# GRU input products of two steps by twenty-one chunk products instead of twenty-two, with outputs read as snapshots of one accumulating bank

**Trace summary.** How to read it: one execution, slowest core, us unless ns; L and a number is a source line. 1 busy time by engine, 2 the same in 40 slices (tenths; PEclk the granted TensorE clock), 3 DMA queues, 4 the chain that set the end, 5 groups by cost and what they waited for, 6 DMA issues and landing times.

```text
span 1055.7 us, 13183 instructions
## 1 busy us (share of the span) xinstructions
PE 1041.9 (99%) x4442; PEld 834.6 (79%) x4442; DVE 567.8 (54%) x1263; ACT 487.1 (46%) x1100; POOL 269.1 (25%) x271
## 2 busy tenths in 40 slices
PE   9899999999999999999999999999999999999997
PEld 6678888888888888888888888888888888888885
DVE  6855454454554554554554645545545546455454
ACT  7454344454444553444544445534445444445342
POOL 2432312322223323123222133231233221332310
PEclk9999999999999999999999999999999999999999
DMA  8010100101101101001011011011011010110100
GB/s 300 20 41 20 41 31 29 40 22 38 40 20 40 40 20 40 34 25 40 29 31 40 20 40 40 20 40 37 22 40 32 27 40 20 40 40 20 40 30 21
DMA packets 22341, 40.82 MB, mean 39 GB/s; under 512 B 2349, under 2 KB 2605, under 8 KB 22329
## 3 DMA queue, kind: packets, MB, share of 16 engines
q1 hardware_dynamic: 22184, 40.40, 11.5%
q10 hardware_dynamic: 144, 0.26, 0.1%
HBM read 23.88 MB, written 16.78 MB: 39 GB/s over the span
## 4 chain that ended last, share of the span: by engine, by line
PE 93%; DVE 2%; DMA 1%; ACT 1%; SPq 1%; issue 1%; POOL 0%; DVEq 0%; ACTq 0%; POOLq 0%
PE ps_a L260 24%; PE ps_hn L260 16%; PE ps_in L260 16%; PE ps_c L260 12%; PE ps_b L260 12%; PE ps_d L260 8%; PE ps_f L260 4%; DMA raw<-w_ih 1%; ACT hT L427 1%; DMA raw<-w_hh 1%; DVE raw L643 0%; DVE scratch L716 0%; SPq L215 0%; DVE wr_lo L640 0%; SPq L222 0%
## 5 line engine op out<-in xcount | busy, mean ns | idle before, releaser
L564 POOL TENSOR_TENSOR x_lo<-x_raw,x_hi 128x512 fp32r<-128x512 f32 x64 | 84.7, 1323 | 456.6 <-ACT x_hi L427 456.6
L694 DVE TENSOR_TENSOR scratch<-scratch,ps_hn 128x512 f32<-128x512 f32 x64 | 43.9, 686 | 290.5 <-PE ps_hn L260 289.7
L427 ACT ACTIVATE hT<-hT_blocks 32x128 f32<-32x128 f32 x441 | 135.4, 307 | 60.1 <-DVE hT_blocks L647 55.7
L564 POOL TENSOR_TENSOR s_lo<-s_raw,s_hi 128x512 fp32r<-128x512 f32 x62 | 91.5, 1476 | 224.2 <-ACT s_hi L427 224.2
L655 DVE COPY hT<-hT_blocks 32x128 f32<-32x128 f32 x567 | 123.2, 217 | 8.9
L260 PE MATMUL ps_in<-wn_hi,x_hi 128*128 128x512 f32 x256 | 101.4, 396 | 0.8 <-ACT ps_in L427 0.8
L260 PE MATMUL ps_hn<-wh_hi,hT_lo 128*128 128x512 f32 x256 | 101.3, 396 | 0.0
L260 PE MATMUL ps_in<-wn_hi,x_lo 128*128 128x512 f32 x256 | 101.3, 396 | 0.0
L260 PE MATMUL ps_in<-wn_lo,x_hi 128*128 128x512 f32 x256 | 101.3, 396 | 0.0
L260 PE MATMUL ps_hn<-wh_hi,hT_hi 128*128 128x512 f32 x256 | 101.3, 396 | 0.0
L260 PE MATMUL ps_hn<-wh_lo,hT_hi 128*128 128x512 f32 x256 | 101.3, 396 | 0.0
(11 more groups left out here) (138 smaller groups left out, 2412.5 us busy)
## 6 DMA issues: line engine op xcount, KB each, us to landing
x_raw<-x_t SPq DMA_DIRECT2D x63, 256.0 KB, 2.7
out_t<-out_both SPq DMA_DIRECT2D x63, 256.0 KB, 2.0
raw<-w_ih SPq DMA_DIRECT2D x4, 512.0 KB, 6.3
raw<-w_ih SPq DMA_DIRECT2D x4, 256.0 KB, 4.6
scratch<-w_hh SPq DMA_DIRECT2D x2, 512.0 KB, 8.5
raw<-w_hh SPq DMA_DIRECT2D x2, 512.0 KB, 6.4
out_both<-w_hh SPq DMA_DIRECT2D x1, 512.0 KB, 9.5
s_raw<-w_hh SPq DMA_DIRECT2D x1, 512.0 KB, 9.9
```

Source lines behind the costliest of these rows:

```text
L427: return nc.scalar.activation(to, what, ACT.Copy)
L564: return tt(to, what, hi.bitcast(f32), sub)
L694: tt(r_ghn, r_gate, ps_hn[:, :], mult).then_inc(r_ghn_ready, 1)
```

**Starting point.**

- time, median: 1056.18 us
- profiled execution: 1057.88 us, span 1055.7 us
- TensorE matmuls: 1041.9 us busy (99%), 4442 instructions
- VectorE: 567.8 us (54%), 1263 instructions
- ScalarE: 487.1 us (46%), 1100 instructions
- GpSimd: 269.1 us (25%), 271 instructions
- granted TensorE clock: nine tenths or more in each of the 40 slices
- chain that ended last: PE 93%, DVE 2%, DMA 1%, ACT 1%

**Reference program.**

```python
for t in range(64):
    gi = x[:, t] @ W_ih + b_ih          # [128, 512] @ [512, 1536]
    gh = h @ W_hh + b_hh
    r = sigmoid(gi_r + gh_r)
    z = sigmoid(gi_z + gh_z)
    n = tanh(gi_n + r * gh_n)
    h = (1 - z) * n + z * h
    out[:, t] = x[:, t] + h
```

**Modification.** From the third pair on, the input products of both steps and all three gates come from 21 chunk products, each of one chunk (or a sum of chunks) of the inputs with one 128x512 block (or sum of blocks) of weights. The first two pairs are plain, with 24. Nine sums of input chunks a pair are made by GpSimd, and 18 sums of weight blocks are made once, by GpSimd too, from `W_ih` blocks that are loaded a second and third time. Bank `ps_r1` accumulates through a pair and is copied out in between (`chain_16`, `chain_1`, `chain_519`); VectorE adds or subtracts those copies in the banks of the other outputs. The first window has 10 chunk products, the second 11. The bank of the new gate is begun by VectorE from the shared bank `ps_g` and no longer by a ScalarE copy of the bias.

```diff
...
+EARLY = (17, 10, 12, 15, 11, 21, 16, 1, 3)
+LATE = (4, 13, 14, 20, 7, 9, 8, 18, 5)
...
+        def left_parts(group, k):
+            x = 2 * C * k
+            return {0: ((slice(0, 2), sums[:, SUM_2:SUM_3 + 1, :]), (slice(2, 4), x_chunks[:, x + 1:x + 7:5, :])),
+                    1: ((slice(4, 9), sums[:, SUM_11:SUM_4 + 1, :]), (slice(9, 11), x_chunks[:, x:x + 4:3, :])),
+                    2: ((slice(4, 6), sums[:, SUM_19:SUM_5 + 1, :]), (slice(6, 8), x_chunks[:, x + 4:x + 8:3, :]))}[group]
...
         @block.sync
...
+            for at, over in zip(second_time, PH[2:]):
+                sp.wait_ge(w_lo_ready[over], 1)
+                load_again(at)
...
             for u in range(UNROLL):
                 step(u, u, True)
+                if u == 1:
+                    for n in EARLY:
+                        sp.wait_ge(w_lo_ready[PF[n]], 1)
+                    for at in third_time:
+                        load_again(at)
...
         @block.tensor
...
+            def product(out, n, first=False, last=False, waits=False):
+                if waits and n in PF:
+                    pe.wait_ge(w_lo_ready[PF[n]], 1)
+                left, factor = LEFT[n], FACTOR[n]
+                return products(out, l_hi[:, left, :], l_lo[:, left, :], w_hi[:, factor, :], w_lo[:, factor, :], first, last)
...
-            def first_window(p, q):
-                pe.wait_ge(b_ready, p)
-                pe.wait_ge(s34_lo_ready, p)
-                pair_product(ps_b, s34_hi, s34_lo, 1, R22)
-                pe.wait_ge(c_ready, p)
-                pair_product(ps_c, x0_hi, x0_lo, 1, R21)
-                pair_product(ps_a[q], s34_hi, s34_lo, 0, T3).then_inc(p7_done, 1)
-                new_gate_inputs(x0_hi, x0_lo, 2 * p)
+            def first_window(p, k, waits=False):
+                pe.wait_ge(chain_begun, p - 1)
+                pe.wait_ge(l_lo_ready[1], p - 1)
+                product(ps_r1, 16, waits=waits).then_inc(p16_done, 1)
+                product(ps_r0, 12, waits=waits)
+                product(ps_r0, 15, waits=waits)
+                pe.wait_ge(in_begun, 2 * p - 3)
+                product(ps_in, 11, waits=waits)
+                product(ps_in, 17, last=True, waits=waits)
+                pe.wait_ge(chain_16_kept, p - 1)
+                product(ps_r1, 1, waits=waits).then_inc(p1_done, 1)
+                pe.wait_ge(seed_z1_ready, p - 1)
+                product(ps_z1[k], 4, waits=waits)
+                product(ps_z1[k], 13, waits=waits)
+                product(ps_z0, 14, first=True, waits=waits)
+                product(ps_z0, 20, waits=waits).then_inc(first_inputs_done, 1)
+            def open_next(p, waits=False):
+                pe.wait_ge(l_lo_ready[0], p - 1)
+                product(ps_g, 3, first=True, waits=waits).then_inc(p3_done, 1)
+            def begin_next(p, waits=False):
+                pe.wait_ge(seed_r0_ready, p)
+                product(ps_r0, 2, waits=waits)
+                product(ps_r0, 6, waits=waits).then_inc(p26_done, 1)
+            def share_next(p, waits=False):
+                pe.wait_ge(p3_kept, p - 1)
+                product(ps_g, 10, waits=waits)
+                product(ps_g, 21, last=True, waits=waits).then_inc(g_done, 1)
+            def second_window(p, more=True, waits=False):
+                pe.wait_ge(chain_1_kept, p - 1)
+                pe.wait_ge(l_lo_ready[2], p - 1)
+                product(ps_r1, 5, waits=waits)
+                product(ps_r1, 19, waits=waits).then_inc(p519_done, 1)
+                pe.wait_ge(in_begun, 2 * p - 2)
                 if more:
+                    open_next(p + 1)
+                    begin_next(p + 1)
+                product(ps_in, 7, waits=waits)
+                product(ps_in, 9, last=True, waits=waits)
                 if more:
+                    share_next(p + 1)
+                pe.wait_ge(chain_519_kept, p - 1)
+                product(ps_r1, 8, waits=waits)
+                product(ps_r1, 18, waits=waits).then_inc(second_inputs_done, 1)
...
         @block.scalar
...
+            def round_left(group, p, turn, k):
+                (sum_slots, sums_of), (x_slots, x_of) = left_parts(group, k)
+                act.wait_ge(x_loaded[2 * k], 16 * (turn + 1))
+                act.wait_ge(x_loaded[2 * k + 1], 16 * (turn + 1))
+                copy(l_hi[:, x_slots, :], x_of)
+                act.wait_ge(l_sum_ready[group], p - 1)
+                copy(l_hi[:, sum_slots, :], sums_of).then_inc(l_hi_ready[group], 1)
...
+            def keep_p3(p, first=False):
+                act.wait_ge(p3_done, p - 1)
...
+                copy(chain_2, ps_g[:, :]).then_inc(p3_kept, 1)
+            def keep_chain_16(p, first=False):
+                act.wait_ge(p16_done, p - 1)
...
+                copy(chain_1, ps_r1[:, :]).then_inc(chain_16_kept, 1)
...
             act.wait_ge(bias_z_ready, 1)
+            seed(ps_z1[0], BIAS_Z, seed_z1_ready)
+            act.wait_ge(second_inputs_done, 2)
+            round_left(1, 2, 1, 0)
+            reset_gate(3, ps_r1)
+            for n in LATE[:4]:
+                round_piece(PF[n])
+            new_gate(3)
+            update_gate(3, ps_z1[1])
+            keep_chain_16(2, first=True)
+            new_state(3)
+            def first_step(p, turn, k, first=False, more=True):
+                t = 2 * p
+                act.wait_ge(p1_done, p - 1)
+                copy(chain_2, ps_r1[:, :]).then_inc(chain_1_kept, 1)
+                act.wait_ge(first_inputs_done, p + 1)
+                round_left(2, p, turn, k)
+                reset_gate(t, ps_r0)
+                if more:
+                    act.wait_ge(r_ready, t + 1)
+                    seed(ps_r0, BIAS_R, seed_r0_ready)
+                    round_left(0, p + 1, turn + k, 1 - k)
...
+                new_gate(t)
+                update_gate(t, ps_z0)
+                act.wait_ge(p519_done, p - 1)
+                copy(chain_1, ps_r1[:, :]).then_inc(chain_519_kept, 1)
+                if more:
+                    keep_p3(p + 1)
+                new_state(t)
...
         @block.gpsimd
...
+            def factor(n, a, b, op):
+                tt(at[HOME[n]], a, b, op).then_inc(f_sum_ready[n], 1)
...
+            pool.wait_ge(loaded_again[GATE_R, HC], 32)
+            factor(13, z[2], r[2], add)
+            factor(14, z[0], z[2], add)
+            pool.wait_ge(loaded_again[GATE_N, 0], 16)
+            factor(9, n_[0], z[0], sub)
+            factor(8, z[0], r[0], add)
+            factor(20, z[3], z[0], sub)
+            pool.wait_ge(loaded_again[GATE_N, 3], 16)
+            tt(n_[3], n_[3], z[3], sub).then_inc(part_sum_ready, 1)
+            tt(n_[1], z[1], n_[1], sub).then_inc(part_sum_ready, 1)
+            pool.wait_ge(part_sum_ready, 4)
+            factor(7, n_[1], n_[3], sub)
+            sums_of_other_groups(2, 0)
+            low_left(1, 2, 0)
...
+            def of_pair(p, turn, k, more=True):
+                low_left(2, p, k)
...
+                sums_of_first_group(p + 1, turn + k, 1 - k)
+                low_left(0, p + 1, 1 - k)
+                pool.wait_ge(second_inputs_done, p + 1)
+                sums_of_other_groups(p + 1, 1 - k)
+                low_left(1, p + 1, 1 - k)
...
         @block.vector
...
-            def combine_b(p, q):
-                dve.wait_ge(p56_done, p)
-                tt(fifth, ps_f[:, :], bias[:, BIAS_ZR, :], add).then_inc(fifth_ready, 1)
-                dve.wait_ge(fifth_ready, p)
-                tt(ps_b[:, :], ps_a[q][:, :], fifth, add).then_inc(b_ready, 1)
-            def combine_d(p, q):
-                dve.wait_ge(p7_done, p)
-                tt(ps_d[:, :], ps_a[q][:, :], fifth, add).then_inc(d_ready, 1)
+            def begin_new_gate(p, t):
+                dve.wait_ge(g_done, p - 1)
+                dve.wait_ge(pre_n_ready, t)
+                tt(ps_in[:, :], ps_g[:, :], bias[:, BIAS_IN, :], add).then_inc(in_begun, 1)
+            def first_wholes(p, k):
+                dve.wait_ge(chain_16_kept, p - 1)
+                dve.wait_ge(first_inputs_done, p + 1)
+                tt(ps_in[:, :], ps_in[:, :], chain_1, sub).then_inc(in_whole, 1)
+                dve.wait_ge(chain_1_kept, p - 1)
+                tt(chain_2, ps_z1[k][:, :], chain_2, sub).then_inc(z0_part_ready, 1)
+                dve.wait_ge(z0_part_ready, p - 1)
+                tt(ps_z0[:, :], ps_z0[:, :], chain_2, add).then_inc(z0_whole, 1)
+            def second_wholes(p, k):
+                dve.wait_ge(chain_519_kept, p - 1)
+                dve.wait_ge(second_inputs_done, p + 1)
+                tt(ps_z1[k][:, :], ps_z1[k][:, :], chain_1, sub).then_inc(z1_whole, 1)
+                tt(ps_in[:, :], ps_in[:, :], chain_1, sub).then_inc(in_whole, 1)
+            def begin_chain(p):
+                dve.wait_ge(r_ready, 2 * p)
+                dve.wait_ge(p26_done, p - 1)
+                dve.wait_ge(p3_kept, p - 1)
+                tt(ps_r1[:, :], ps_r0[:, :], chain_2, add).then_inc(chain_begun, 1)
```

(237 more changed lines are left out.)

438 lines of the change are left out of this document (186 added, 252 removed).

**Outcome.** The kernel now needs 0.69% less time.

The changed kernel takes 1048.86 us (median of 4 runs, 1048.63 to 1051.15) against 1056.11 us before (median of 4 runs): ratio 0.9931, 95% interval 0.9915 to 0.9946. It is faster, by 7.25 us, about half of the 14.7 us that were forecast, and near the upper end of the range.

The account below looks back on a forecast made before the run. The prediction took TensorE to bound the kernel: 83 matmuls less at 0.233 us save 19.3 us, giving 1036.8 us, and about 5 us for the start led to a forecast of 1041.5 us, range 1035 to 1049 us.

Parts of the forecast that it names:

- The count of matmuls: Whole kernel, on TensorE: 83 matmuls less at 0.233 us each, 19.3 us saved, which gives 1036.8 us.
- the steady pairs: Pairs after the start: VectorE's five more operations of about 0.69 us fall where it idles; no steady stall expected.
- the danger that the forecast named: State chain, slack about 1 us: some 0.8 us wait in each of 60 windows, 48 us more; slower: 0.06.
- The term for the start: Start of the kernel: GpSimd's weight sums after reloads and ScalarE's wait for input sums cost 5 us, between 1 and 10.
- The length of one add: GpSimd in the start: 18 weight sums and four partial ones at about 1.4 us each.
- The wait that it named: Start, fourth step: ScalarE waits for the input sums before the reset gate; no size of its own, within the 5 us.
- the base: Time after the matmul saving alone, before the start cost: 1036.8 us.

Follow-up runs that it names:

- run 52: Not a label of a run: the sentence says that by 120 us the changed kernel had executed 52 matmuls less than the kernel before.

**Why the prediction was right in direction and half wrong in size.**

**The count of matmuls and the steady pairs held.** The forecast said 83 matmuls less at 0.233 us each, 19.3 us, and no steady stall. The changed kernel has 4359 matmuls for 4442, and from 120 to 900 us TensorE is busy all the time at 0.233 us a matmul, as before. VectorE's busy share rose there from 53% to 64% at no cost (210.83 and 254.18 us busy in 400), and the danger that the forecast named, a wait in each window because the chain that makes the new state has only about 1 us of slack, did not come. With all weight sums left out and the same number of matmuls the kernel took 1033.77 us, so the steady part gives the whole gain.

**The term for the start was mis-sized.** The forecast put 5 us, 1 to 10, on making the combined weights in the start, on top of 1036.8 us. It was 12.1 us (1048.86 less 1036.8). By 120 us the changed kernel had run 52 matmuls less than the one before, which is 12.1 us of TensorE's time as well. Against the kernel without the weight sums it was 15.1 us, of which 13.5 us were the length of GpSimd's adds alone: with them cut to 16 columns, and all loads, rounding and splitting kept, the kernel took 1035.35 us. This is the main cause of the missing half of the gain. The length of one add was not the mistake: the forecast took 1.4 us, and they took 1.26 us each in the third step and 1.45 us in the second (6.30 us for five, 10.14 us for seven; it counted four partial sums, and there are five). What it had no working for was how that work reaches TensorE.

**What it missed: GpSimd's adds hold up VectorE.** The forecast counted them as GpSimd's own time, in an engine with time to spare. In the third step eight of them ran beside the nine short block copies that bring the transposed state into place; these took 9.93 us instead of 2.06 us, and TensorE waited 5.70 us for the split state. The granted clock fell to its lower level within that wait, and the next eight matmuls took 3.54 us, some 1.7 us more than at 0.233 us each. That the adds do this by themselves is shown by the kernel before with eight such adds beside one step's copies: nothing waited for them, the copies took 10.09 us, and the kernel rose from 1056.7 to 1066.18 us. With 24 memsets there instead the copies took 4.58 us. The Trainium skill, "SBUF — State Buffer", section "SBUF: two separate sides", calls the port pair that VectorE and GpSimd share an exclusive lock: whichever starts first has it for its whole instruction and the other "fully blocks", and a VectorE operation with two SBUF inputs is concerned only against a GpSimd operation that reads SBUF. The traces agree: on average each of nine copies took 1.12 us beside adds of 1.24 us and 0.51 us beside memsets of 0.50 us, and the two halves of the state's low part, with two SBUF inputs, took 0.76 us beside memsets and 1.42 us beside adds.

**How much of the 13.5 us that is.** Between 20 and 120 us TensorE's waits sum to 14.2 us in the changed kernel and to 2.8 us with the adds cut to 16 columns. The difference of 11.4 us and the 1.7 us of lower clock make 13.1 of the 13.5 us. The waits that went stand behind VectorE work that was longer beside full adds: 3.04 us behind copies of 5.33 us instead of 2.09, 2.20 us behind five low parts of combined weights of 5.65 us instead of 3.10, 5.70 us (1.10 us of it stays) behind copies of 9.93 us instead of 2.10, and 0.86 us after four low parts of 4.56 us instead of 2.54. In the changed kernel, VectorE and ScalarE together wait 0.36 us for GpSimd between 20 and 100 us. So the hold-up is read from the rows as nearly the whole cost; a run that keeps the adds' length and takes only the hold-up away was not made.

**The wait that it named did not come.** The forecast said that ScalarE waits, before the reset gate of the fourth step, for sums of inputs that stand behind the late weight sums in GpSimd's queue. In the changed kernel ScalarE did not wait there, since VectorE's chain was later. With the late weight sums begun only after the block copies, these were back at 2.06 us, but ScalarE waited 8.32 us for just those sums of inputs, TensorE waited 4.14 us for the inputs' low part that came 4.2 us later than in the changed kernel, and the kernel took 1051.12 us, no less than the changed one. So moving the sums exchanges one wait for another. Whether the queue would also cost if GpSimd were neither late nor holding VectorE up stays open.

**A small error in the base.** 1036.8 us kept the start waits of the kernel before, among them 1.46, 0.83, 0.78 and 0.75 us between 30 and 60 us. The kernel without weight sums has none of these and is 3.0 us below 1036.8. That they came with the old kernel's own combined weights and splits is likely and was not tested.

**What to carry to other kernels.**

That GpSimd has time to spare does not make its work free for VectorE: ask which VectorE instructions run beside it, and count for each short copy one whole GpSimd instruction. A one-time preparation is priced by the chain that it runs beside, and moving it in time helps only if nothing waits for what stands behind it in its queue. Before a saving is summed per iteration, see how much the start adds: here 12.1 us of start ate nearly two thirds of the 19.3 us that fewer matmuls gave.

**What was unexpected in the hardware.**

- Nine VectorE copies of 32x128 float32 took 2.06 us alone, 4.58 us beside memsets of GpSimd of 0.50 us each, and 9.93 and 10.09 us beside its adds of about 1.25 us each: the price follows the length of one GpSimd instruction, not the share of its time.
- Operations with two SBUF inputs grew beside adds (the two halves of the state's low part, `hT_lo`, from 0.76 to 1.42 us) and not beside memsets (0.76 us). The add into `ps_r`, with one input in PSUM, took its usual 0.70 us beside GpSimd's 1.54 us subtraction of two SBUF blocks in the kernel with the late sums moved.
- The granted clock fell to half during the wait of 5.70 us in the changed kernel (0.60 from 80 to 81 us, 0.50 up to 87 us), and not with those of 3.04 and 2.20 us. In the kernel with the late sums moved it fell with a wait of 2.89 us in the same place as the one of 3.04 us, ahead of all that was moved (0.50 from 40 to 46 us). Near the end of the kernel before it fell after a wait of 1.92 us (0.50 from 1042 to 1044 us), and with the memsets a wait of 1.93 us there left it at 1.00. So in these rows the length of one wait does not tell whether the clock falls.
